# New instruction orders and banks for an eight-layer attention network with experts, its opening and its routing placed anew

## The chip, the cores and the metric

One Trainium2 chip, all 8 of its cores. Every core runs the same program on its own share of the tokens. The metric is the time on the device of the slowest core, in microseconds (us).

## The reference

The input is two sequences of 1024 tokens of 128 features. It is normalised per token, and then goes two ways whose results meet at the end.

```
xn = layernorm(x)
for i in range(8):                      # 8 layers, 16 heads of 64: 1024 channels
    Q = elu(xn @ Wq + bq) + 1;  K = elu(xn @ Wk + bk) + 1;  V = xn @ Wv + bv
    KV = sum over tokens of K * V;  sumK = sum over tokens of K
    att = Q * KV / (Q * sumK + 1e-6)    # elementwise in the 1024 channels
    x = layernorm(gelu(att @ Wo + bo) + x) * s1 + o1
    x = layernorm(gelu(gelu(x @ W1 + b1) @ W2 + b2) + x) * s2 + o2
# experts, on xn: softmax over 32 scores, 8 groups of 4, the best 4 groups, the best 4 experts in them
g = silu(sum over chosen experts of w_e * expert_e(xn) + shared(xn))
out = x_input + x * g
```

## The kernel before, in words

**Tiling.** Channels lie on the 128 partitions, tokens along the free dimension. A core holds the 1024 tokens of its sequence as two halves of 512, a (which contains its own 256 tokens) and b, because each layer's sums run over the whole sequence; the last layer is done for its own tokens alone. A layer's 1024 channels are 8 blocks, so q:0_a is the query product of block 0 for half a. Each of q, k and v is three matrix products (upper part of the weights by upper part of the state, lower by upper, upper by lower), which add up in one of the 8 banks of PSUM. A bank is filled by TensorE, read by the others and then filled anew.

**A layer.** Projections q, k, v (lines 1140 to 1160); ScalarE takes exp of k and q (lines 989, 996), VectorE makes phi_k (696), the product with v and its sum (kv, 705) and phi_q (714), and between exp_q and phi_q GpSimd applies a clipped scaling (curve_q, 1107). The sums give half_mean and with it scaled output weights (sums, half, mean, scale_wo, 717 to 755), which GpSimd adds up (wsum, 1127 to 1136) for a constant term (const, 1201 to 1213), whose bias VectorE forms in bias_y (756 to 768). ScalarE takes the logarithm and tanh of phi_q (1001, 1014), TensorE the output product (out), then come gelu_y, a norm, the up products, gelu (hidden), the down products, gelu_down and a second norm. The state is then split in state_hi and state_lo for the next layer. Next to it run the experts: three pairs a layer, from layer 1 on (pair_up, pair_tanh, pair_sigmoid, pair_silu, pair_product, later pair_weigh).

**Orders written out.** Every engine runs a list of steps, written by hand or found by a search, that repeats for each layer (PE_ORDER 234, ACT_ORDER 253, DVE_ORDER 275, POOL_ORDER 297) with a list for the last layer (PE_LAST and so on). A step whose name ends in "-" belongs to the layer before. `steps` (335) strings the lists together and leaves out of the first pass what would belong to layer -1. BANK_STEPS (308) says which fills share a bank; a fill waits for the last reader of the fill before it in its bank (`wait_bank`, 414).

**The opening.** Half a is normalised, transposed and split before the lists start. Half b and the second halves of the weights follow inside them: each engine has a table late_opening (670, 972, 1096) from the number of a step in its list to what is done before it. On VectorE these are normalise, split_weights and state_lower_part; on ScalarE the guess of 1/sqrt, the copies of the state from the banks in which it was transposed, and own_copy (962), a copy of the own tokens for the experts; on GpSimd the split of the second v weights and split_up (1070), which makes upper and lower parts of layer 0's up weights. TensorE transposes half b before step TURN_STEP (196, 1177). The two banks used for transposing are those that the lists open last (404 to 410).

**The loads.** SyncE issues them in order. After those of layer 0 it waits for split_up, and only then loads for layer 1:

```
sp.wait_ge(up_split, 1)
load_up(sp, 1)
for m in (1, 2, 0):
    for g in range(2):
        sp.wait_ge(w_split[m][g], 1)
        load_projection(sp, 1, m, g)
```

Here m is 0 for q, 1 for k, 2 for v, g the half of the columns. After that come the experts' weights w13 and the loads of the later layers. VectorE converts the loaded weights of the next layer in the steps upper_q, upper_k, upper_v (897 to 912) and split_q, split_k (914 to 919), each of which waits for the landing of its part; GpSimd makes the lower part of v (split_v) and of up (split_u).

**Routing.** The choice of experts is 40 small VectorE instructions, each of which waits for the one before by a semaphore (`routing`, 603). Five follow bias_y of layer 0; the other 35 are issued two before each VectorE step from the first norm of layer 0 on (681 to 688). TensorE turns the weights found (turn_weights) in the place of pair_spread:1 in layer 1, and VectorE copies them in the place of pair_weigh:1.

## Time and profile before

| what | value |
|---|---|
| median of 3 runs | 582.07 us (581.78 to 582.15) |
| the profiled execution | 582.13 us |
| its span, slowest core (0) | 580.1 us |
| spans of the other cores | 578.2 to 579.0 us |
| mean granted TensorE clock of the cores | 0.993 to 0.997 |
| TensorE / ScalarE / VectorE / GpSimd busy | 95% / 89% / 83% / 49% of the span |

The span runs from the first to the last instruction of the slowest core; the time of an execution is 2.0 us more. PE is TensorE's matrix products, PEld its weight loads, DVE VectorE, ACT ScalarE, POOL GpSimd, SP SyncE. L705 is line 705 of the kernel. A row of the timeline gives the start, the duration (of several merged instructions: from the first start to the last end), the engine, the line, the operation, what it writes and reads, and in brackets the idle time before it with what ended it.

### The profile page before, as it was taken

Reading aid. Unit: us, or ns where it says so; the run is one execution under the profiler, and the core shown is the slowest. Engines: PE = TensorE matmul, PEld = TensorE weight load, DVE = VectorE, ACT = ScalarE, POOL = GpSimd, SP = SyncE. Lnnn points to the kernel's source line nnn. Section 1 sums busy time; section 2 is a strip of 40 time slices with the busy share of each in tenths; the row PEclk is TensorE's granted clock in tenths of the full one; section 3 lists DMA queues with packets and bytes.
Section 4 is the critical chain, followed back from the end, with each engine's and each line's share of the span. In section 5 each row is a group of like instructions: output and inputs, shape, how many; then the busy total and the mean of one; then the engine's idle time right before and its main releaser. Section 6 shows DMA issues by size and latency. Waiting matters only on the chain.

```text
span 580.1 us, 7527 instructions; the slowest of 8 cores (578.2 to 580.1 us)
## 1 busy us (share of the span) xinstructions
PE 550.4 (95%) x2022; PEld 365.8 (63%) x2022; DVE 483.3 (83%) x1219; ACT 514.2 (89%) x793; POOL 282.9 (49%) x190
## 2 busy tenths in 40 slices
PE   7899969999999999999999999999999999999995
PEld 7576435774567755577455774567746677466784
DVE  5889696996789977999779996899968999688962
ACT  2699968899999999999999999998999989998685
POOL 2697202993139821498215972159721596213210
PEclk9899998999999999999999999999999999999999
DMA  7017004001050010140102301033000320012000
...
DMA packets 15610, 27.79 MB, mean 48 GB/s; under 512 B 2320, under 2 KB 4816, under 8 KB 15312
## 3 DMA queue, kind: packets, MB, share of 16 engines
...
q14 instruction: 26, 0.21, 0.1%
HBM read 27.14 MB, written 0.16 MB: 47 GB/s over the span
## 4 chain that ended last, share of the span: by engine, by line
ACT 35%; DVE 30%; issue 16%; PE 15%; POOL 3%; ACTq 0%; DVEq 0%; POOLq 0%
ACT L933 12%; ACT query L1014 10%; DVE phi_k L696 10%; DVE query L714 6%; DVE phi_k L705 4%; ACT y L1054 2%; ACT y L1059 2%; ACT query L1001 2%; POOL query L1107 2%; PE bank L1265 2%; PE bank L1152 2%; ACT y L1041 2%; PE bank L1269 2%; PE bank L1158 2%; PE bank L1266 2%
## 5 line engine op out<-in xcount | busy, mean ns | idle before, releaser
L1107 POOL TENSOR_SCALAR query<-query 128x512 int32<-128x512 f32 x112 | 217.2, 1959 | 45.1 <-ACT query L996 45.1
L1198 PE MATMUL bank<-query,wo_scaled 128*128 128x512 f32 (+1 forms) x240 | 105.3, 580 | 0.0
L989 ACT ACTIVATE phi_k<-bank,bias_k_steps 128x512 int32<-128x512 f32 x128 | 87.1, 688 | 14.9 <-PE bank L1158 13.8
L933 ACT ACT_TABLE_LOAD x76 | 97.5, 1283 | 1.3
L696 DVE SCALAR_TENSOR_TENSOR phi_k<-bank,bias_k,phi_k 128x512 f32<-128x512 f32 x128 | 92.2, 742 | 3.8 <-ACT phi_k L989 3.3
L996 ACT ACTIVATE query<-bank,table_f 128x512 f32<-128x512 f32 (+1 forms) x120 | 79.2, 675 | 10.8 <-PE bank L1158 10.5
L714 DVE SCALAR_TENSOR_TENSOR query<-bank,bias_q,query 128x512 f32<-128x512 f32 (+1 forms) x120 | 85.1, 724 | 1.6 <-POOL query L1107 1.5
L705 DVE CUSTOM_DVE_ANT_0 phi_k<-phi_k,bank 128x512 f32<-128x512 f32 x128 | 85.2, 679 | 1.2 <-PE bank L1158 1.0
L1064 POOL TENSOR_TENSOR wv_l<-raw_v,wv_h 128x512 fp32r<-128x512 f32 x16 | 22.7, 1416 | 114.5 <-DVE wv_h L905 113.4
L1014 ACT ACTIVATE query<-query,half_ln_c 128x512 f32<-128x512 f32 (+1 forms) x120 | 74.2, 696 | 0.3 <-DVE half_ln_c L729 0.2
L1198 PEld LDWEIGHTS bank<-query,wo_scaled 128*128 128x128 f32 x240 | 44.7, 190 | 42.0 <-issue 32.1
L1001 ACT ACTIVATE query<-query 128x512 f32<-128x512 f32 (+1 forms) x120 | 69.9, 612 | 0.9 <-DVE query L714 0.9
L1275 PE MATMUL bank<-hidden,ff 128*128 128x512 f32 (+1 forms) x120 | 55.1, 583 | 0.5
L1152 PE MATMUL bank<-state_h,wv_h 128*128 128x512 f32 x128 | 53.3, 416 | 2.2 <-DVE part_kv L705 1.0
L1152 PE MATMUL bank<-state_h,wq_h 128*128 128x512 f32 (+1 forms) x120 | 48.8, 406 | 6.3 <-DVE state_h L888 3.2
L1152 PE MATMUL bank<-state_h,wk_h 128*128 128x512 f32 x128 | 51.9, 406 | 1.4 <-DVE state_h L888 0.5
L1158 PE MATMUL bank<-state_l,wk_h 128*128 128x512 f32 x128 | 50.8, 397 | 0.1
L1158 PE MATMUL bank<-state_l,wv_h 128*128 128x512 f32 x128 | 50.8, 397 | 0.0
L1153 PE MATMUL bank<-state_h,wv_l 128*128 128x512 f32 x128 | 50.8, 397 | 0.0
L1153 PE MATMUL bank<-state_h,wk_l 128*128 128x512 f32 x128 | 50.5, 395 | 0.0
L1037 ACT ACTIVATE hidden<-bank,table_g 128x512 f32<-128x512 f32 (+1 forms) x60 | 40.1, 674 | 10.1 <-PE bank L1269 9.0
L1158 PE MATMUL bank<-state_l,wq_h 128*128 128x512 f32 (+1 forms) x120 | 47.4, 395 | 0.3
...
## 6 DMA issues: line engine op xcount, KB each, us to landing
...
```

The lines of the kernel that those rows point to most:

```text
L696: v.scalar_tensor_tensor(out=place, in0=bank_of("k", b, h)[:, :], scalar=bias_k1[:, layer, b:b + 1], in1=place.bitcast(I32), op0=ALU.add, ...
L705: v.tensor_tensor_reduce(place[:, :], place[:, :], bank_of("v", b, h)[:, :], 1.0, 0.0, ALU.mult, ALU.add, part_kv[:, h, b:b + 1]).then_inc ...
L714: v.scalar_tensor_tensor(out=place, in0=bank_of("q", b, h)[:, 0:n], scalar=bias_q1[:, layer, b:b + 1], in1=place.bitcast(I32), op0=ALU.add ...
L933: sc.preload_act_table_set(name)
L989: sc.activation(phi_k[u % RING_K][:, :].bitcast(I32), bank_of("k", b, h)[:, :], ACT.Exp, scale=1.0 / K_STEPS, bias=bias_k_steps[:, layer, ...
L1001: sc.activation(query[u % RING_Q][:, 0:n], query[u % RING_Q][:, 0:n], ACT.Ln, bias=Q_FLOOR)\
L1014: sc.activation(query[u % RING_Q][:, 0:n], query[u % RING_Q][:, 0:n], ACT.Tanh, scale=0.5, bias=half_c[:, b:b + 1]).then_inc(tanh_done, 1)
L1107: pool.tensor_scalar(place.bitcast(I32), place, 1.0, Q_STEPS, ALU.min, ALU.mult)\
L1152: pe.matmul(o, w_h[m][g][:, cols], state_h[:, at], start=True, stop=False)
L1153: pe.matmul(o, w_l[m][g][:, cols], state_h[:, at], start=False, stop=False)
L1158: pe.matmul(o, w_h[m][g][:, cols], state_l[:, at], start=False, stop=True).then_inc(ready, 1)
L1198: pe.matmul(bank_of(kind, 0, h)[:, 0:n], wg[:, b, :], query[u % RING_Q][:, 0:n], start=(b == 0), stop=(b == CB - 1)).then_inc(out_done[h], 1)
```

## The change

Four things are changed. All orders and the table of banks are new. The steps of the opening have other places in the lists: VectorE's splits of the second q and k weights stand at steps 0 and 1 and its lower part of half b's state at step 11, ScalarE's at 0, 1, 3, 8 and 13, TensorE transposes before step 6, GpSimd's split of v at step 1 and split_up at step 17. GpSimd's list is rotated: it now begins with steps of the layer before, so in the first pass steps 0 to 3 are curve_q:0_a to 3_a, steps 4 to 15 the other twelve curves of layer 0, step 16 wsum, step 17 split_v:0. The copy of the own tokens is done by GpSimd from the state, at step 16, with a semaphore of its own. And the 35 routing instructions are issued three before each of sq1_hi, norm1, sq2_hi and norm2 of layer 0, and, from the steps of layer 1 on, one before each kv and phi_q. SyncE's part is not changed. In the diff the orders of ScalarE and those of the last layer are left out, and of the others only the new text is shown.

```diff
--- before.py
+++ after.py
@@ -117,8 +117,8 @@
         consts, opened = sem("constants_ready"), sem("vector_opening_steps")
-        ln_x_ready, root_ready, upper_ready, copied = (sem(n) for n in (
-            "ln_of_input_variance", "rstd_guess", "state_upper_copied", "state_copied"))
+        ln_x_ready, root_ready, upper_ready, copied, own_copied = (sem(n) for n in (
+            "ln_of_input_variance", "rstd_guess", "state_upper_copied", "state_copied", "own_tokens_copied"))
         turned, x_own_kept, logits_ready = (sem(n) for n in ("transposed", "x_own_kept", "logits_ready"))
@@ -193,7 +193,7 @@
-TURN_STEP = 7
+TURN_STEP = 6
...
 PE_ORDER = """
+    q:0_a k:0_a k:1_a centre2_b- v:0_a q:1_a k:2_a q:2_a k:3_a q:3_a var2_b- v:1_a k:4_a q:4_a q:5_a v:2_a k:5_a
+    k:6_a v:3_a q:6_a k:7_a v:4_a q:7_a k:0_b q:0_b k:1_b q:1_b k:2_b k:3_b v:5_a q:2_b q:3_b v:6_a v:7_a k:4_b
+    q:4_b k:5_b k:6_b v:0_b q:5_b k:7_b q:6_b q:7_b v:1_b v:2_b v:3_b v:4_b v:5_b v:6_b v:7_b pre1_a out:0_a
+    out:1_a out:2_a out:3_a out:4_a out:5_a out:6_a const out:7_a out:0_b out:1_b pair_up:2- centre1_a out:2_b
+    out:3_b out:4_b var1_a pair_spread:1 out:5_b out:6_b out:7_b pair_up:0 up:0_a up:1_a up:2_a centre1_b up:3_a
+    pre2_a down:0_a var1_b down:1_a down:2_a down:3_a pair_up:1 up:0_b up:1_b centre2_a up:2_b up:3_b down:0_b
+    var2_a down:1_b down:2_b down:3_b
...
 DVE_ORDER = """
+    y2_lo_b- split_q:1- phi_k:0_a phi_k:1_a sq2_hi_b- sq2_lo_b- phi_q:0_a kv:0_a phi_k:2_a phi_k:3_a phi_q:1_a
+    kv:1_a phi_q:2_a norm2_b- phi_k:4_a state_hi_b- phi_q:3_a state_lo_b- kv:2_a phi_k:5_a phi_q:4_a phi_k:6_a
+    kv:3_a phi_q:5_a phi_k:7_a phi_q:6_a kv:4_a phi_k:0_b phi_q:7_a phi_k:1_b phi_k:2_b phi_q:0_b kv:5_a
+    phi_k:3_b phi_q:1_b kv:6_a sums:0 kv:7_a phi_q:2_b phi_k:4_b phi_q:3_b phi_k:5_b kv:0_b phi_q:4_b phi_k:6_b
+    phi_k:7_b sums:1 half:0 kv:1_b kv:2_b kv:3_b half:1 mean:0 scale_wo:0 kv:4_b kv:5_b kv:6_b kv:7_b mean:1
+    scale_wo:1 phi_q:5_b phi_q:6_b phi_q:7_b upper_q:0 upper_v:0 bias_y y1_hi_a y1_lo_a sq1_hi_a upper_v:1
+    sq1_lo_a upper_k:0 upper_q:1 split_k:0 pair_weigh:0 pair_weigh:1 norm1_a mid_hi_a mid_lo_a upper_k:1 sum1_b
+    y1_hi_b y1_lo_b pair_sigmoid:2- pair_silu:2- pair_sigmoid:0 pair_product:2- sq1_hi_b sq1_lo_b pair_silu:0
+    pair_product:0 norm1_b mid_hi_b mid_lo_b y2_hi_a y2_lo_a pair_sigmoid:1 sq2_hi_a split_q:0 sq2_lo_a
+    pair_weigh:2 split_k:1 upper_u pair_silu:1 pair_product:1 norm2_a state_hi_a state_lo_a sum2_b y2_hi_b
...
 POOL_ORDER = """
-    curve_q:0_a curve_q:1_a curve_q:2_a curve_q:3_a curve_q:4_a curve_q:5_a curve_q:6_a curve_q:7_a curve_q:0_b
-    curve_q:1_b curve_q:2_b curve_q:3_b curve_q:4_b curve_q:5_b curve_q:6_b curve_q:7_b wsum split_v:0 split_v:1
-    split_u
+    curve_q:4_a- curve_q:5_a- curve_q:6_a- curve_q:7_a- curve_q:0_b- curve_q:1_b- curve_q:2_b- curve_q:3_b-
+    curve_q:4_b- curve_q:5_b- curve_q:6_b- curve_q:7_b- wsum- split_v:0- split_v:1- split_u- curve_q:0_a
+    curve_q:1_a curve_q:2_a curve_q:3_a
...
 BANK_STEPS = [
+    "k:2_a k:4_a v:4_a v:6_a v:0_b v:4_b out:0_a pre2_a pair_up:2",
+    "q:1_a q:5_a k:1_b q:3_b v:2_b v:5_b pair_up:0 up:0_b down:0_b",
+    "q:2_a q:6_a k:2_b k:4_b q:5_b pair_spread:1 up:3_a up:3_b",
+    "q:0_a q:3_a v:3_a q:1_b k:6_b v:3_b v:7_b const up:0_a",
+    "v:0_a v:1_a k:6_a q:0_b q:4_b q:7_b out:0_b down:0_a up:1_b",
+    "k:5_a q:7_a v:5_a v:7_a q:6_b up:1_a var1_b up:2_b centre2_b",
+    "k:0_a v:2_a k:7_a k:3_b k:5_b v:1_b pre1_a centre1_b pair_up:1 var2_b",
+    "k:1_a k:3_a q:4_a k:0_b q:2_b k:7_b v:6_b var1_a up:2_a var2_a",
...
@@ -417,7 +418,7 @@
             h = (TURN_A, TURN_B).index(bank)
-            pe.wait_ge(copied, h + 2)
+            pe.wait_ge(copied, h + 1)
             pe.wait_ge(opened, mark[f"state_lower{h}"])
@@ -667,10 +668,11 @@
     statistics(1)
-    late_opening = {2: (normalise, 1), 4: (split_weights, 1, 1), 6: (split_weights, 0, 1), 9: (state_lower_part, 1)}
+    late_opening = {0: (split_weights, 0, 1), 1: (split_weights, 1, 1), 2: (normalise, 1), 11: (state_lower_part, 1)}
     v.wait_ge(opened, n_opened[0])
     next_of = routing()
+    ROUTING_AT = {"sq1_hi": 3, "norm1": 3, "sq2_hi": 3, "norm2": 3}, {"kv": 1, "phi_q": 1, "sq2_hi": 3, "norm2": 3}
     routing_on = logits_next = False
@@ -682,7 +684,7 @@
         if routing_on:
-            for _ in range(2):
+            for _ in range(ROUTING_AT[min(layer, 1)].get(kind, 0)):
                 next(next_of, None)
@@ -803,7 +805,7 @@
             if layer == 0:
-                v.wait_ge(copied, (1, 3)[h])
+                v.wait_ge(copied, h + 1)
             v.scalar_tensor_tensor(out=y[:, at], in0=state[:, at], scalar=bias, in1=y[:, at], op0=ALU.add,
@@ -850,6 +852,8 @@
         elif kind in ("norm1", "norm2"):
+            if (kind, layer, h) == ("norm2", 0, 0):
+                v.wait_ge(own_copied, 1)
 
@@ -959,9 +963,6 @@
 
-    def own_copy():
-        sc.activation(x_own_t[:, :], turn_ps[0][:, 0:OWN], ACT.Copy).then_inc(copied, 1)
-
     guess_rstd(0)
@@ -969,7 +970,7 @@
     sc.wait_ge(opened, mark["biases"])
-    late_opening = {1: (guess_rstd, 1), 2: (state_copy, 0), 4: (own_copy,), 7: (state_upper_part, 1), 10: (upper_value_weights, 1), 12: (state_copy, 1)}
+    late_opening = {0: (upper_value_weights, 1), 1: (guess_rstd, 1), 3: (state_copy, 0), 8: (state_upper_part, 1), 13: (state_copy, 1)}
 
@@ -1067,6 +1068,10 @@
 
+    def own_copy():
+        pool.wait_ge(copied, 1)
+        pool.tensor_copy(x_own_t[:, :], state[:, 0:OWN]).then_inc(own_copied, 1)
+
     def split_up():
@@ -1093,7 +1098,7 @@
     split_weights(2, 0)
-    late_opening = {4: (split_weights, 2, 1), 8: (split_up,)}
+    late_opening = {1: (split_weights, 2, 1), 16: (own_copy,), 17: (split_up,)}
 
@@ -1281,7 +1286,7 @@
                 pe.wait_ge(w13_in, 16)
-                pe.wait_ge(copied, 2)
+                pe.wait_ge(own_copied, 1)
             wait_bank(pe, fill)
```

## Rows read from the trace of the kernel before

**Rows 1.** The page, section 1: busy us (share of the span) by engine.
```profile
PE 550.4 (95%) x2022; PEld 365.8 (63%) x2022; DVE 483.3 (83%) x1219; ACT 514.2 (89%) x793; POOL 282.9 (49%) x190
```

**Rows 2.** Busy us by stretch: length, then PE, PEld, DVE, ACT, POOL; clock; DMA.
```profile
14.90:51.80 36.90, 33.34 (x130) 24.29 (x129) 32.13 (x81) 29.71 (x54) 30.55 (x19) 0.95 0.30 91
51.80:97.80 46.00, 39.87 (x117) 21.23 (x116) 35.28 (x106) 38.59 (x52) 9.74 (x8) 0.96 0.16 43
97.80:128.40 30.60, 30.23 (x128) 23.32 (x127) 29.82 (x74) 28.34 (x49) 27.90 (x15) 1.00 0.15 50
...
240.70:271.30 30.60, 30.21 (x127) 23.31 (x127) 30.46 (x76) 28.30 (x49) 28.01 (x15) 1.00 0.29 83
271.30:312.20 40.90, 39.65 (x126) 22.28 (x125) 31.73 (x76) 39.55 (x54) 10.24 (x8) 1.00 0.05 14
```

**Rows 3.** Waits of ScalarE, 51.8 to 97.8 us: total, times, longest.
```profile
ACT hidden L1037 <- PE bank L1269: 5.0, 4, 2.8
```

**Rows 4.** Timeline of ScalarE, second stretch of layer 3.
```profile
283.36 0.69 ACT L1032 ACTIVATE y<-bank,bias_y 128x512 f32<-128x512 f32 x1
...
303.01 1.38 ACT L1037 ACTIVATE hidden<-bank,table_g 128x512 f32<-128x512 f32 x2 [0.64 <-PE bank L1269]
...
312.23 0.69 ACT L996 ACTIVATE query<-bank,table_f 128x512 f32<-128x512 f32 x1
```

**Rows 5.** Timeline of VectorE and TensorE around up:0_b of layer 3.
```profile
301.23 0.75 DVE L879 SCALAR_TENSOR_TENSOR y_l<-mid,table_g,y_h 128x512 fp32r<-128x512 f32 x1
...
302.03 0.47 PE L1265 MATMUL bank<-y_h,up_h 128*128 128x512 f32 x1 [0.18 <-ACT y L1041]
```

**Rows 6.** Timeline of GpSimd, layer 0.
```profile
36.97 0.61 POOL L1072 CAST up_h<-up 128x512 fp32r<-128x512 f32 x1
37.66 1.30 POOL L1064 TENSOR_TENSOR up_l<-up,up_h 128x512 fp32r<-128x512 f32 x1
...
58.99 1.27 POOL L1133 TENSOR_TENSOR wo_scaled_sum<-wo_scaled 128x512 f32<-128x512 f32 x1 [4.10 <-DVE wo_scaled L754]
60.34 1.26 POOL L1133 TENSOR_TENSOR wo_scaled_sum<-wo_scaled_sum 128x256 f32<-128x256 f32 x2
```

**Rows 7.** Timeline of SyncE, the loads for layer 1.
```profile
38.99 0.33 SPq L140 DMA_DIRECT2D up<-in_ff  x1
...
41.27 0.91 SPq L137 DMA_DIRECT2D raw_q<-in_wqkv  x2
```

**Rows 8.** Landing of the loads of raw_q after their issue.
```profile
DMA to landing us min/median/max: 6.0/6.6/7.7
```

**Rows 9.** Timeline of VectorE, end of layer 0's projections.
```profile
58.82 2.06 DVE L714 SCALAR_TENSOR_TENSOR query<-bank,bias_q,query 128x512 f32<-128x512 f32 x3
```

**Rows 10.** Timeline of ScalarE: layer 0's gelu_y:a, layer 1's first exp.
```profile
63.80 0.69 ACT L1032 ACTIVATE y<-bank,bias_y 128x512 f32<-128x512 f32 x1
...
97.80 0.69 ACT L996 ACTIVATE query<-bank,table_f 128x512 f32<-128x512 f32 x1
```

**Rows 11.** Timeline of GpSimd and VectorE, layer 0; L535 is routing.
```profile
81.42 1.27 POOL L1064 TENSOR_TENSOR wv_l<-raw_v,wv_h 128x512 fp32r<-128x512 f32 x1 [13.99 <-DVE wv_h L905]
81.47 1.29 DVE L535 TENSOR_TENSOR more<-masked,best 128x64 f32<-128x64 f32 x1
...
83.29 0.21 DVE L535 TENSOR_TENSOR tie<-masked,best 128x64 f32<-128x64 f32 x1
83.54 0.23 DVE L535 TENSOR_TENSOR cw<-masked,best 128x64 f32<-128x64 f32 x1
83.68 0.74 DVE L865 SCALAR_TENSOR_TENSOR mid<-bank,table_g,y 128x512 f32<-128x512 f32 x1
```

**Rows 12.** Timeline of VectorE: state_l without and with GpSimd's curve.
```profile
95.83 0.75 DVE L892 SCALAR_TENSOR_TENSOR state_l<-state,table_g,state_h 128x512 fp32r<-128x512 f32 x1
...
252.16 1.07 DVE L892 SCALAR_TENSOR_TENSOR state_l<-state,table_g,state_h 128x512 fp32r<-128x512 f32 x1
```

More of the change, by code:

```diff
@@ L269, in recurrent_attention_gated_by_experts @@
[L269 to L272 removed]
+                exp_k:0_a square2_b- exp_k:1_a exp_k:2_a ln_var2_b- rstd2_b- exp_q:0_a exp_q:1_a exp_q:2_a exp_k:3_a
@@ L280, in recurrent_attention_gated_by_experts @@
-                kv:1_b kv:2_b half:0 kv:3_b mean:0 kv:4_b half:1 scale_wo:0 kv:5_b kv:6_b kv:7_b mean:1 scale_wo:1 phi_q:5_b
-                phi_q:6_b phi_q:7_b pair_weigh:0 bias_y upper_k:0 pair_weigh:1 y1_hi_a y1_lo_a upper_v:0 sq1_hi_a sq1_lo_a
-                upper_q:0 split_k:0 split_q:0 norm1_a mid_hi_a mid_lo_a sum1_b y1_hi_b upper_q:1 pair_sigmoid:2- y1_lo_b
-                sq1_hi_b sq1_lo_b upper_k:1 upper_v:1 split_q:1 norm1_b mid_hi_b mid_lo_b y2_hi_a y2_lo_a pair_silu:2-
-                pair_product:2- pair_sigmoid:0 pair_silu:0 sq2_hi_a sq2_lo_a pair_sigmoid:1 upper_u split_k:1 pair_silu:1
@@ L292, in recurrent_attention_gated_by_experts @@
-                phi_q:5_a phi_k:6_b phi_k:7_b sums:1 kv:1_b kv:2_b half:0 phi_q:6_a half:1 kv:3_b mean:0 kv:4_b phi_q:7_a
-                scale_wo:0 kv:5_b kv:6_b kv:7_b mean:1 scale_wo:1 pair_weigh:0 bias_y norm1_a mid_hi_a mid_lo_a gate
-                weigh_centre_a norm2_a
+                y2_lo_b- split_q:1- phi_k:0_a sq2_hi_b- sq2_lo_b- kv:0_a phi_k:1_a phi_k:2_a norm2_b- state_hi_b-
+                state_lo_b- phi_q:0_a kv:1_a kv:2_a phi_k:3_a phi_k:4_a phi_k:5_a phi_q:1_a kv:3_a kv:4_a phi_q:2_a
@@ L295, in recurrent_attention_gated_by_experts @@
+                phi_k:6_a phi_k:7_a phi_k:0_b phi_k:1_b phi_k:2_b kv:5_a phi_k:3_b sums:0 phi_q:3_a kv:6_a phi_k:4_b
+                phi_q:4_a kv:7_a phi_k:5_b kv:0_b phi_q:5_a phi_k:6_b phi_k:7_b kv:1_b sums:1 half:0 kv:2_b half:1 kv:3_b
+                mean:0 scale_wo:0 phi_q:6_a kv:4_b phi_q:7_a kv:5_b kv:6_b kv:7_b mean:1 scale_wo:1 pair_weigh:0 bias_y
+                norm1_a mid_hi_a mid_lo_a gate weigh_centre_a norm2_a
             """.split()
             POOL_ORDER = """
-                curve_q:0_a curve_q:1_a curve_q:2_a curve_q:3_a curve_q:4_a curve_q:5_a curve_q:6_a curve_q:7_a curve_q:0_b
```

63 lines of the change are left out of this document (24 added, 39 removed), and 8 rows, old and new, of the table BANK_STEPS.

## The prediction

> **What bounds the kernel now.** I read the page first: TensorE is busy for 550.4 of 580.1 us [rows 1], so little can be won by doing less on it, and what an order can change is waits. The profiled execution took 582.13 us, its span 580.1, and the median of three runs is 582.07, so a change in the span carries over one to one.
>
> Then I cut the span into stretches by the block of the network [rows 2]. Each inner layer has two stretches that repeat to 0.1 us. In the first (240.7 to 271.3) VectorE is busy 30.46 of 30.60 us: it sets the pace of the projections. In the second (271.3 to 312.2) ScalarE is busy 39.55 of 40.90 us: its tanh, gelu, square, logarithm and table loads form one nearly unbroken line. TensorE is busy 30.21 + 39.65 of 71.50 us there, so 1.64 us a layer is all that it lets show as idle. Layer 0 is the exception: its two stretches take 36.9 and 46.0 us. In the second ScalarE waited 5.0 us for the up products [rows 3], because VectorE does 35 small routing instructions between the norms.
>
> **The change, part by part.**
>
> *1. Routing taken out of layer 0's second stretch.* Now two routing instructions precede every VectorE step after the first norm. After the change three precede each of sq1_hi:b, norm1:b, sq2_hi:a and norm2:a of layer 0, all places where VectorE waits for ScalarE. The best estimate for layer 0 is the repeating layer: from the gelu of y:a to the first exp of the next layer it needs 312.23 - 283.36 = 28.87 us [rows 4] against 97.80 - 63.80 = 34.00 us in layer 0 [rows 10]. Gain 5.1 us, entered in the sum with part 3. Bounds: 4 (some of the 12 show) to 6.
>
> *2. The same routing put into layer 1's first stretch.* 12 of 35 are done, so 23 are left: three each at sq2_hi:b and norm2:b of layer 0, which run inside layer 1's projections, then one before each phi_q and kv, the last before kv:6_a. That is the stretch where VectorE had 29.82 of 30.60 us busy [rows 2], so they lie on the path and nothing hides them. Price: in a pair the first, on which the next depends, takes 83.54 - 83.29 = 0.25 us of VectorE and the second, which nothing waits for, 83.68 - 83.54 = 0.14 [rows 11]. Seventeen singles at 0.14 are 2.4 us, and two threes at 0.25 + 0.25 + 0.14 are 1.3: 3.7 us. On top comes GpSimd: where its weight difference of 1.27 us ran, the routing instruction beside it took 1.29 us [rows 11], and beside its curve a state_l took 1.07 us instead of 0.75 [rows 12]. The curve runs for 27.90 of these 30.60 us [rows 2]. I estimate a fifth of that 0.32 for each of the 23, which adds 1.4, and take 5.0 us. Bounds: 2.5 (the narrow ones at half the price, no contention) to 8 (0.2 us of contention each); a gain is excluded, as the stretch has no gap to fill.
>
> *3. GpSimd's split of the up weights moves from step 8 to step 17, behind wsum.* This is the step that I expect to decide. Step 8 is curve_q:0_b of layer 0; with the list rotated, step 17 is split_v:0 of layer 0, so the split comes after the three sums of the scaled Wo, which wait for scale_wo:1. TensorE does not mind, since up:0_a comes after the first norm. But SyncE waits for this split before it issues the loads of layer 1: up, then two k, two v and two q parts, in that order. VectorE wants the first q part first: the new list has upper_q:0 right behind phi_q:7_b, ahead of bias_y, and bias_y releases gelu_y:a on ScalarE, behind which the remaining tanh of half b and then everything else queue.
> The times: wsum starts at 58.99, when scale_wo:1 is done, and ends at 60.34 + 1.26 = 61.6; the split costs 0.61, then 0.08 of handing over, then 1.30 [rows 6], so it ends at 63.6 (now 38.96). SyncE issues up 0.03 us later and the first q part 41.27 - 38.99 = 2.28 us after that [rows 7], at 65.9, and such a part lands 6.6 us after its issue, 6.0 to 7.7 [rows 8]: 72.5 us. VectorE has finished phi_q:7_b at 58.82 + 2.06 = 60.9 [rows 9], and stands for 11.6 us. Then upper_q:0 and upper_v:0 (0.7 together, an estimate from the like conversion's 0.61 on GpSimd, the slower engine), and bias_y's 0.22 and 0.1 for ScalarE to start, lead to gelu_y:a at 73.5 in place of 63.80 [rows 10]: 9.7 us later. Bounds: 8.5 to 11.5.
> With part 1, the first exp of layer 1 comes at 73.5 + 28.87 = 102.4 less 0.54 (part 5), plus 0.17 for the exp of the logits, which ScalarE has in its line only here: 102.0 against 97.80, a loss of 4.2 us. TensorE stands for some 10 us and can come back at a lower granted clock: in layer 0's second stretch, which has waits of 1 to 2 us, the mean was 0.96 [rows 2]. At 1.2 instead of 2.4 GHz this is 0.04 x 46 / 0.5 = 3.7 us in the lower state, 1.8 us lost to TensorE. Behind ScalarE's line most of another such visit hides: I take 0.3, bounds 0 and 1.8.
>
> *4. The opening of half b.* The splits of the second q and k weights come before and between the first phi_k, where VectorE waits anyway, so about 1.1 us of them leaves its busy stretch; but normalise:b comes 0.8 us later for it, so do the transposes, and the state's copy is wanted by k:5_a (the last but one bank to open) instead of v:2_a. GpSimd no longer has 1.9 us of split in the middle of its curves. The first stretch of layer 0 is 36.9 us against 30.6 in a repeating layer [rows 2], so it could gain up to 6; following both lists through the first 12 VectorE steps I find the new one 0.7 us behind and then 1.1 ahead. I take -0.4, bounds -2.5 and +2. The own tokens' copy (0.4 us) leaves ScalarE, which waits there, and goes to GpSimd ahead of wsum, where that waited 4.10 us [rows 6]: nothing. If that cover went, wsum and const would be 0.4 later.
>
> *5. New banks and orders in the repeating layers.* Contents of both stretches stay as they are: nine kv, thirteen phi_q and all phi_k before sums:1, the same ScalarE line from tanh:0_a on. The one wait of size in ScalarE's line is 0.64 us before hidden:0_b [rows 4]. It is that long because up:0_b stands 0.18 us behind the expert product [rows 5], until gelu_down:a has read the bank that up:0_b now shares with down:0_a. In the new table the fill before it is pair_up:0, whose product is taken long before. Then up:0_b can follow pair_up:1 at once, and only its third product waits, for mid_lo:b, done at 301.23 + 0.75 = 301.98 [rows 5]; with that product's 0.40 hidden:0_b comes at about 302.47, 0.54 earlier. Against it, pre2_a now follows pair_up:2- in its bank and stands perhaps 0.3 us for pair_product:2-, which TensorE makes good before norm1:b. Six layers at -0.54: -3.2 us. Bounds: -1.35 each, all that ScalarE's line has of idle time (-8.1), and +0.3 each (+2). The last layer's new order: 0, plus or minus 1.
>
> Sum: 4.2 + 0.3 + 5.0 - 0.4 - 3.2 = +5.9 us on 582.1, thus **588.0 us**.
>
> **The rivals.**
> *A, routing costs nothing in layer 1*: VectorE's small instructions fill moments that the busy column hides. Against it: no wait longer than 0.6 us shows in that stretch (29.82 of 30.60). Then 588.0 - 5.0 = 583.0, and with a third of the price left 584.7. Chance 0.17.
> *B, GpSimd locks VectorE out.* Rows 11 show a whole weight difference waited out, rows 12 only 0.32 us of a curve. If every routing instruction with two inputs in SBUF (16 of the 23) waited for the end of a 1.92 us curve, half of one times its 0.91 share is 0.87 us each: 13.9 in place of 1.4, so 600.5 us. Chance 0.07. The Trainium skill, "SBUF — State Buffer", section "SBUF: two separate sides", speaks for this one and against the change: it calls the port pair that VectorE and GpSimd share a lock held for the whole instruction, taken by a VectorE operation with two SBUF inputs. The trace agrees for the weight difference and disagrees for the curve.
> *C, the other side: the new order takes out nearly every wait of the repeating layers.* Its place is TensorE's 1.64 us of idle time a layer [rows 2], its price 6 x 1.64 = 9.8 in place of 3.2: 581.4, and with part 2 at its lower bound 579. It decides from 1.5 us a layer. Against it: ScalarE's line has only 1.35 us of gaps, part of them the hundredths between one instruction and the next. Chance 0.12, of which 0.03 lies within 0.2%.
> *D, the standstill costs more*: a late landing (+1.1) and a clock visit in full (+1.5), opening +1.5: 592. Chance 0.06.
> That the change does not do what it says is no rival: the last routing instruction precedes kv:6_a of layer 1, and TensorE turns the weights after var1_a.
>
> **How the numbers follow.** The forecast has 0.58. All but C are slower: 0.58 + 0.17 + 0.07 + 0.06 = 0.88; 0.03 within 0.2% (1.2 us, about what a measurement of this kernel can tell from no change); 0.09 faster. The range 583.0 to 592.5 leaves out B and C (0.19), and takes in A, D and the bounds of parts 2 to 4.
>
> **What would show it.** In the new profile: SyncE's load of up for layer 1 near 63.6 us; a VectorE wait of 10 us or more before wq_h near 61 us, ended by a raw_q DMA; gelu_y:a of layer 0 near 73.5; ScalarE waits for hidden below 1 us in layer 0 after that; layer 1's first stretch 35 to 36 us, with routing inside; the repeating layers at 71.0 instead of 71.55 us. I am wrong if the load goes out before 50 us, if that wait is under 5 us, or if layer 1's first stretch stays under 32.

## The result and the profile after

The changed kernel takes **599.85 us** (median of six runs) against 582.09: **1.0303 times** the time before, interval 1.028 to 1.0326. The forecast was 588.0, the range ended at 592.5.

In some executions of several kernels, the one before among them, a pair of cores was granted 0.81 of the clock from about 30 to 190 us and ended 5 to 14 us later, and one chip granted every kernel less throughout (the kernel before took 596.9 us on it), both for reasons that stay open, so "undisturbed" below names executions and cores without that pair's clock.

The three undisturbed executions of the changed kernel took 598.1 to 598.6 us. In the profiled one six undisturbed cores have spans of 593 to 595 us; the slowest core before had 580.1.

The stretches of core 0 in the changed kernel, cut as in [rows 2] (length, then busy time of PE, PEld, DVE, ACT, POOL; clock; DMA):

```profile
14.50:50.30 35.80, 31.61 (x128) 24.48 (x127) 31.47 (x81) 28.72 (x51) 28.83 (x17) 0.95 0.05 17
50.30:103.60 53.30, 40.47 (x118) 21.57 (x117) 33.28 (x81) 38.78 (x53) 12.52 (x11) 0.90 0.34 98
103.60:138.80 35.20, 31.50 (x129) 23.01 (x128) 34.89 (x99) 29.00 (x49) 28.56 (x15) 1.00 0.16 44
...
251.50:282.80 31.30, 30.68 (x128) 23.32 (x127) 31.11 (x75) 29.30 (x51) 28.55 (x15) 1.00 0.20 59
282.80:323.80 41.00, 39.85 (x125) 22.31 (x125) 33.03 (x76) 39.53 (x54) 9.63 (x8) 1.00 0.11 33
```

Against [rows 2] layer 0's second stretch grew by 7.3 us (53.3 for 46.0), layer 1's first by 4.6 (35.2 for 30.6), and the repeating layer shown by 0.8 (72.3 for 71.5), where the forecast had it 0.5 shorter. Layer 0's first stretch is 1.1 shorter.

GpSimd's and SyncE's timeline of layer 0, to be read beside [rows 6] and [rows 7]:

```profile
53.88 0.43 POOL L1073 COPY x_own_t<-state 128x256 f32<-128x256 f32 x1
58.04 1.27 POOL L1138 TENSOR_TENSOR wo_scaled_sum<-wo_scaled 128x512 f32<-128x512 f32 x1 [3.73 <-DVE wo_scaled L756]
59.39 1.26 POOL L1138 TENSOR_TENSOR wo_scaled_sum<-wo_scaled_sum 128x256 f32<-128x256 f32 x2
60.72 0.61 POOL L1077 CAST up_h<-up 128x512 fp32r<-128x512 f32 x1
61.41 1.26 POOL L1065 TENSOR_TENSOR up_l<-up,up_h 128x512 fp32r<-128x512 f32 x1
```

```profile
62.70 0.33 SPq L140 DMA_DIRECT2D up<-in_ff  x1
...
64.98 0.90 SPq L137 DMA_DIRECT2D raw_q<-in_wqkv  x2
```

VectorE, at what ought to be bias_y:

```profile
57.88 2.06 DVE L716 SCALAR_TENSOR_TENSOR query<-bank,bias_q,query 128x512 f32<-128x512 f32 x3
72.33 0.43 DVE L915 TENSOR_SCALAR wq_h<-raw_q 128x512 fp32r<-128x512 f32 x1 [12.39 <-DMA raw_q<-in_wqkv]
72.67 0.42 DVE L909 CAST wv_h<-raw_v 128x512 fp32r<-128x512 f32 x1
73.00 0.21 DVE L769 TENSOR_SCALAR bias_y<-bank,table_g 128x1 f32<-128x1 f32 x1
```

ScalarE's gelu_y:a and the first exp of layer 1, for [rows 10], and ScalarE's waits from 50.3 to 103.6 us, for [rows 3]:

```profile
73.25 0.69 ACT L1033 ACTIVATE y<-bank,bias_y 128x512 f32<-128x512 f32 x1 [10.88 <-DVE bias_y L769]
...
103.61 0.69 ACT L997 ACTIVATE query<-bank,table_f 128x512 f32<-128x512 f32 x1
```

```profile
ACT y L1033 <- DVE bias_y L769: 10.9, 1, 10.9
ACT hidden L1038 <- PE bank L1274: 1.4, 2, 0.7
ACT y L1055 <- PE bank L1259: 1.1, 1, 1.1
ACT y L1047 <- PE bank L1247: 0.5, 1, 0.5
```

The chain is the forecast one, link by link: the split ends at 62.67, the load goes out at 62.70, VectorE stands 12.39 us for the first part of raw_q, the gelu starts at 73.25. After that comes what was not forecast in size. Two windows right behind the standstill (clock in the third column from the end):

```profile
69.00:80.00 11.00, 4.62 (x7) 2.22 (x8) 5.92 (x14) 6.18 (x9) 2.86 (x2) 0.53 0.97 305
80.00:104.00 24.00, 22.31 (x69) 11.93 (x68) 18.47 (x40) 21.00 (x28) 1.31 (x2) 1.00 0.16 35
```

TensorE stood with the others (it did nothing from 65 to 69.4 us) and is then granted 0.53 for 11 us, which is nearly all the lower level of 1.2 GHz. From gelu_y:a to the first exp it is 30.36 us, where the forecast had 28.50 (102.0 - 73.5).

In the repeating layers the line to look at is one of VectorE's smallest instructions, the addition of 128x4 sums in the step sums:0, beside GpSimd's curves (four merged, so each starts 1.90 us behind the last; the third at 275.1):

```profile
275.19 0.58 DVE L723 TENSOR_TENSOR sum_k<-part_k 128x4 f32<-128x4 f32 x1
```

```profile
271.32 7.63 POOL L1112 TENSOR_SCALAR query<-query 128x512 int32<-128x512 f32 x4
```

In the kernel before it took 0.20 us, beginning 0.43 us into a curve:

```profile
266.41 3.81 POOL L1107 TENSOR_SCALAR query<-query 128x512 int32<-128x512 f32 x2 [0.56 <-ACT query L996]
...
266.84 0.20 DVE L721 TENSOR_TENSOR sum_k<-part_k 128x4 f32<-128x4 f32 x1
```

And in the second stretch VectorE's upper_k:0 runs beside GpSimd's lower part of v, which the earlier upper_v:1 has released:

```profile
299.74 1.50 DVE L915 TENSOR_SCALAR wk_h<-raw_k 128x512 fp32r<-128x512 f32 x1
301.16 0.41 DVE L915 TENSOR_SCALAR wq_h<-raw_q 128x512 fp32r<-128x512 f32 x1
```

```profile
299.30 1.66 POOL L1065 TENSOR_TENSOR wv_l<-raw_v,wv_h 128x512 fp32r<-128x512 f32 x1 [4.76 <-DVE wv_h L909]
```

upper_k:0 is held up: such a conversion takes 0.42 us alone. GpSimd's instruction is held up too, 1.66 us for 1.27 alone, where sq1_lo:a, with two inputs in SBUF, had begun 0.16 us ahead of it.

The gap ahead of hidden:0_b did shrink, from the 0.64 of [rows 4] to 0.23:

```profile
314.60 1.39 ACT L1038 ACTIVATE hidden<-bank,table_g 128x512 f32<-128x512 f32 x2 [0.23 <-PE bank L1274]
```

### The profile page after: what moved, and what is told of

It is laid out like the page before. It is cut to its first block, busy times and chain, and to the rows that moved or that the text cites. A ratio compares the mean times of both kernels' runs of the same rounds, so it can differ in the third digit from the quotient of the medians.

```text
span 600.7 us, 7529 instructions; the slowest of 8 cores (593.1 to 600.7 us)
## 1 busy us (share of the span) xinstructions
PE 567.5 (94%) x2022; PEld 380.8 (63%) x2022; DVE 495.4 (82%) x1219; ACT 520.0 (87%) x792; POOL 283.7 (47%) x191
## 4 chain that ended last, share of the span: by engine, by line
PE 38%; DVE 29%; ACT 16%; issue 13%; DMA 1%; POOL 1%; SPq 0%; DVEq 0%; ACTq 0%; POOLq 0%
DVE phi_k L698 7%; PE bank L1280 6%; ACT query L1015 6%; DVE query L716 6%; PE bank L1157 5%; PE bank L1163 5%; PE bank L1158 5%; PE bank L1203 5%; DVE phi_k L707 4%; ACT L937 4%; DVE wk_h L915 2%; PE bank L1274 2%; PE bank L1270 1%; PE bank L1271 1%; ACT query L1002 1%
## 5 line engine op out<-in xcount | busy, mean ns | idle before, releaser
L1203 PE MATMUL bank<-query,wo_scaled 128*128 128x512 f32 (+1 forms) x240 | 113.6, 619 | 0.0
L1203 PEld LDWEIGHTS bank<-query,wo_scaled 128*128 128x128 f32 x240 | 47.0, 201 | 47.1 <-issue 36.0
L1065 POOL TENSOR_TENSOR up_l<-up,up_h 128x512 fp32r<-128x512 f32 x8 | 10.2, 1273 | 133.3 <-DVE up_h L904 133.2
L1280 PE MATMUL bank<-hidden,ff 128*128 128x512 f32 (+1 forms) x120 | 57.6, 606 | 0.0
L1157 PE MATMUL bank<-state_h,wq_h 128*128 128x512 f32 (+1 forms) x120 | 50.4, 420 | 5.3 <-DVE state_h L892 2.4
L1157 PE MATMUL bank<-state_h,wv_h 128*128 128x512 f32 x128 | 53.3, 417 | 1.4 <-DVE query L716 1.4
L1158 PE MATMUL bank<-state_h,wk_l 128*128 128x512 f32 x128 | 51.9, 406 | 0.0
L1158 PE MATMUL bank<-state_h,wq_l 128*128 128x512 f32 (+1 forms) x120 | 48.1, 401 | 0.0
```

Source lines behind the costliest of these rows:

```text
L1157: pe.matmul(o, w_h[m][g][:, cols], state_h[:, at], start=True, stop=False)
L1158: pe.matmul(o, w_l[m][g][:, cols], state_h[:, at], start=False, stop=False)
L1203: pe.matmul(bank_of(kind, 0, h)[:, 0:n], wg[:, b, :], query[u % RING_Q][:, 0:n], start=(b == 0), stop=(b == CB - 1)).then_inc(out_done[h], 1)
L1280: ins = pe.matmul(bank_of(kind, 0, h)[:, 0:width(layer)], ff2[:, b, :], hidden[:, b, tokens(layer, h)], start=(b == 0), stop=(b == FB - 1))
```

## The experiments

**1. The split early again.** The changed kernel with

```diff
-late_opening = {1: (split_weights, 2, 1), 16: (own_copy,), 17: (split_up,)}
+late_opening = {1: (split_weights, 2, 1), 8: (split_up,), 16: (own_copy,)}
```

> The changed kernel with one thing undone: GpSimd splits the up weights before curve_q:0_b again instead of behind wsum. Theory (the late split holds back SyncE's loads of layer 1, VectorE stands for raw_q, and TensorE's clock stays low after it): the up load of layer 1 goes out near 40 us instead of 62.7, VectorE's wait for raw_q is gone, gelu_y:a of layer 0 starts near 64 instead of 73.3, and the stretch from there to the first exp of layer 1 takes 28.5 to 29.0 us instead of 30.4. Layer 1 then begins near 92.7 instead of 103.6, the low clock behind the standstill is gone, and the time falls by 11 us to 587 (1.008 of the kernel before). Rival (the new order of layer 0 itself is slow and the loads hide part of it): gelu_y:a comes after 67 us, and the time stays above 592.

Measured: up goes out at 40.34, gelu_y:a starts at 64.85, the first exp of layer 1 at 93.35, so 28.5 us apart. Of ScalarE's waits for TensorE in between, only the 1.4 us for hidden are left. The one undisturbed execution of five took 587.4 us (ratio with the others 1.0178, 1.0109 to 1.0247), so the reading rests on the stretches, and these are as the theory has them. Layer 0's first stretch is 38.0 us for 35.9, the split lying between the curves again.

**2. The split late, the loads first.** SyncE's order alone:

```diff
-sp.wait_ge(up_split, 1)
-load_up(sp, 1)
 for m in (1, 2, 0):
     ...
+sp.wait_ge(up_split, 1)
+load_up(sp, 1)
```

> The changed kernel with the split of the up weights left where the change put it, behind wsum; only SyncE's order differs: the k, v and q loads of layer 1 are issued before it waits for that split, and the up load after them. Theory (what cost time is that the loads stand in SyncE's line behind the wait): the same as with the early split within 1 us, gelu_y:a of layer 0 near 64, about 587 us. Rival (it is the work of the split on GpSimd beside VectorE at 60 us, or the later wsum, or the late up weights): little comes back, gelu_y:a after 70 us, above 595 us.

Measured: 586.0 us, ratio 1.0063 (1.0047 to 1.008). The first q parts go out at 18.8 us, gelu_y:a starts at 63.6, the second stretch takes 41.1 us instead of 53.3. The up load still goes out late, at 63.84, and nobody misses it. So it was the place in SyncE's queue, not the split's work. The changed kernel pays **12 us** for it: counted from the start of the stretch gelu_y:a comes 10.6 us later, and from there to the first exp it takes 1.6 us more (30.4 for 28.7).

**3. The routing back.** The early split, and `for _ in range(2)` before every step, as before:

> The early split, and with it the routing as in the kernel before: two instructions ahead of every VectorE step from the first norm of layer 0 on. Theory (each place costs about the same: some 4.2 us in layer 1's first stretch against some 5 us in layer 0's second): layer 1's first stretch falls from 35.5 to 31.2 us, layer 0's second stretch grows by 5, ScalarE waits for hidden of layer 0 some 4 to 5 us, and the time is 0.5 to 1 us above that of the early split alone. Rival (routing in layer 1 costs more than it frees in layer 0, since GpSimd's curve runs beside it): the time falls by 2 us or more.

Measured: layer 1's first stretch 31.3 us for 35.2, layer 0's second 43.3 for 40.6. The one undisturbed execution of each took 586.6 and 587.4, and the two stretches give a gain of 1.2, where a loss of 0.5 to 1 was expected: in these orders the old placement costs layer 0 2.7 us more than the new one, not 5.

**4. upper_v:1 later.** The early split, and in VectorE's order

```diff
-y1_lo_a sq1_hi_a upper_v:1 sq1_lo_a upper_k:0
+y1_lo_a sq1_hi_a sq1_lo_a upper_k:0
...
-sq1_hi_b sq1_lo_b pair_silu:0
+sq1_hi_b sq1_lo_b upper_v:1 pair_silu:0
```

> The early split, and VectorE's upper_v:1 moved two steps later, behind sq1_lo:a. Theory (in the changed kernel upper_v:1 finishes so early that GpSimd starts the lower part of v while VectorE does upper_k:0, which takes 1.50 us instead of 0.42; norm1:a comes 0.45 us later and hidden:0_a waits 0.37): upper_k:0 takes 0.4 to 0.6 us, the gap ahead of hidden:0_a is below 0.1 us in layers 2 to 6, the second stretch falls from 41.1 to 40.7 us, and the time falls by 1.5 to 2.5 us against the early split alone. Rival (the slow instruction hides, ScalarE's line is bound elsewhere): another instruction beside GpSimd's becomes as long, and the time is the same within 0.5 us.

The text above has upper_v:1 behind sq1_lo:a. The kernel that ran, here and in experiments 10 to 14, has it behind sq1_lo:b, 19 steps later than the changed kernel. Whether the shorter move would do was not run.

Measured: second stretches of 40.7 us instead of 41.1 in layers 2 to 6. In the profiled execution the undisturbed cores have spans of 581.0 to 581.6 us, where the early split alone had 583 to 585. The conversions of raw_k (duration ns min/median/max) in the changed kernel and here:

```profile
L915 DVE TENSOR_SCALAR wk_h<-raw_k x14: 418/955/1505, 78.8 to 521.6; 128x512 fp32r<-128x512 f32 x14
```

```profile
L916 DVE TENSOR_SCALAR wk_h<-raw_k x14: 419/420/422, 69.3 to 509.4; 128x512 fp32r<-128x512 f32 x14
```

**5. The exchange of banks in the kernel before.**

```diff
-"k:0_a q:2_a q:6_a k:4_b q:6_b const up:2_a var1_b up:1_b"
+"k:0_a q:2_a q:6_a k:4_b q:6_b const up:2_a var1_b up:0_b up:3_b"
-"k:4_a q:7_a v:5_a q:5_b up:0_a down:0_a up:0_b up:3_b var2_a var2_b"
+"k:4_a q:7_a v:5_a q:5_b up:0_a down:0_a up:1_b var2_a var2_b"
```

> The kernel before with its orders untouched and one exchange in its table of banks: up:0_b goes behind var1_b and up:3_b behind up:0_b, and up:1_b takes the place behind down:0_a; so up:0_b no longer shares a bank with down:0_a. Theory (the 0.64 us ahead of hidden:0_b in each repeating layer is this bank's wait for gelu_down:a, and ScalarE's line sets the second stretch): that gap falls to about 0.1 us, the second stretch from 40.9 to 40.4 us in six layers, the first stays at 30.6, and the time falls by 3 us to 579. It would also show that this gain could be had without the changed orders, whose repeating layer takes 72.3 us. Rival (another wait takes the gap's place, such as that for mid_lo:b or for the next square): the gap moves to hidden:1_b or square2:a, and the time is within 0.5 us of before.

This, the first of 6, and 7 ran on the chip with the lower clock (596.9 us for the kernel before), so only differences within it count, and they are taken up at full clock in 6 and 8. Measured: 594.3 us, 2.6 below. The second stretch is 40.6 us on its less affected die, where the two other variants, with the old banks, have 41.0.

**6. The split late in the old orders.** `8: (split_up,)` becomes `17: (split_up,)` in the kernel before:

> The kernel before with one part of the change alone: GpSimd's split of the up weights moved from step 8 to step 17, behind wsum and split_v:0's place. Theory (the gate on SyncE's loads): the up load of layer 1 goes out near 61 to 64 us, the first k part 0.9 us later or more; in this order VectorE's first need of a landed part is upper_k:0, two steps before y1_hi:a, so it waits there near 69 to 71 us, gelu_y:a having started already; ScalarE then waits for the norm, and the first exp of layer 1 comes 4 to 8 us later than before. GpSimd's curves of half b are free of the split, which gives back 0 to 2 us. 585 to 590 us. Rival (the place of the first need is all: only with upper_q:0 ahead of bias_y does a late split cost anything): within 1 us of before.

Measured on that chip: 600.0 us, 3.1 above. Once more elsewhere:

> The kernel before with the late split alone, once more: on the first chip, whose granted clock was lowered in every run of every kernel, it was 3.1 us slower than the kernel before. Theory (its first need of a late load is upper_k:0, behind bias_y, so the delay is some 5 us and part of it falls into waits of ScalarE that layer 0 has anyway): gelu_y:a of layer 0 1 us earlier than before, the first exp of layer 1 3 to 4 us later, 585 to 586.5 us. Rival (the clock behind the standstill costs more where it is otherwise full): 588 us or more.

The one undisturbed execution of four took 583.4 us, 1.3 above, less than the theory gave. The load goes out at 61.49, but VectorE's waits are short:

```profile
65.04 0.43 DVE L911 TENSOR_SCALAR wk_h<-raw_k 128x512 fp32r<-128x512 f32 x1 [3.02 <-DMA raw_k<-in_wqkv]
...
68.73 0.43 DVE L905 CAST wv_h<-raw_v 128x512 fp32r<-128x512 f32 x1 [2.20 <-DMA raw_v<-in_wqkv]
```

Here the first need is a k part, which is issued first, and gelu_y:a has gone ahead at 61.6. The same late split costs 1 us in these orders and 11 in the new ones (598.3 for the 587.4 of experiment 1). By the two traces what differs is which load the first consumer wants and who stands behind that consumer. Moving upper_q:0 alone, which would show it, was not run.

**7. The routing spread in the old orders.** The changed kernel's ROUTING_AT in the kernel before:

> The kernel before with one part of the change alone: its routing spread over two layers as the change has it, three instructions ahead of each sq1_hi, norm1, sq2_hi and norm2 of layer 0, then one ahead of each kv and phi_q. Theory: ScalarE's wait for hidden of layer 0 falls from 5.0 us to below 2, layer 0's second stretch from 46.0 to 41 or 42 us, layer 1's first stretch rises from 30.6 to 34.5 to 35; both together -0.5 us, so 581.5. Rival (the routing beside GpSimd's curves costs more than it frees): the sum is +1 us or more.

Measured: 593.6 us, 3.3 below the 596.9 of that chip. The second stretch of layer 0 is 41.8 us, layer 1's first 34.3 where 31.2 is normal there. That is more gain than expected. Why stays open.

**8. Both.** Experiments 5 and 7 together, on a chip with its full clock:

> The kernel before with the exchange of banks and the changed kernel's spread of the routing (three at a time in layer 0, then one ahead of each kv and phi_q of layer 1). Theory (the parts add up): layer 0's second stretch 41.8 us instead of 46, layer 1's first stretch 34.3 instead of 30.6, six second stretches 0.4 shorter: 582.2 - 4.2 + 3.7 - 2.7 = 579 us. Rival (they overlap, as both end the same waits of ScalarE in layer 0): 580.5 us or more.

Measured: **578.32 us**, ratio 0.9934 (0.9921 to 0.9947). The parts add up: 40.9 and 34.3 us in the two stretches, 40.5 instead of 40.9 in the second ones. Core 0:

```profile
51.80:92.70 40.90, 38.04 (x117) 20.61 (x116) 33.22 (x83) 38.49 (x53) 10.12 (x8) 1.00 0.17 51
92.70:127.00 34.30, 32.09 (x128) 22.81 (x127) 33.39 (x97) 28.73 (x50) 27.70 (x15) 1.00 0.13 39
```

**9. The routing in VectorE's waits, old orders.** Experiment 5 with a table by step, pair_spread:1 behind out:7_b and pair_weigh:1 behind mid_lo_a:

```diff
+ROUTING_AT = {("sq1_hi", 0, 1, None): 5, ("norm1", 0, 1, None): 3, ("sq2_hi", 0, 0, None): 6, ("norm2", 0, 0, None): 3,
+              ("phi_k", 1, 0, 0): 3, ("bias_y", 1, None, None): 4, ("y1_hi", 1, 0, None): 6, ("sq1_hi", 1, 0, None): 5}
```

> The kernel before with the exchange of banks, and its 35 routing instructions placed by the gaps of VectorE: 17 ahead of sq1_hi:b, norm1:b, sq2_hi:a and norm2:a of layer 0, 3 ahead of the first phi_k of layer 1, and 15 in layer 1's second stretch, ahead of bias_y, y1_hi:a and sq1_hi:a, where VectorE waits 1.30, 0.73 and 1.44 us; TensorE turns the weights after out:7_b, VectorE copies them after mid_lo:a. Theory (routing costs nothing where VectorE waits anyway, and the exchange gives 0.44 us a layer): layer 0's second stretch 41.5 to 42.5 us, layer 1's first stretch 30.6 to 31, its second up to 0.5 longer, second stretches 40.5, and the time 575 us, 7 below the kernel before. Rival (a place in which a wait shows is not free, since the instruction behind is released late): layer 1's second stretch grows by 2 us or more, and the time stays above 577.5.

Measured: **576.8 us**, ratio 0.9908 (0.9894 to 0.9922). Layer 1's first stretch is 30.9 us, its second 40.6. The 1.8 us short of the theory lie in the second stretches, 40.8 us here and 40.5 in experiment 8: pair_spread:1 and pair_weigh:1 stand later here in every layer, and which of them costs it was not separated.

**10. The phase of one addition.** The changed kernel with the loads first, upper_v:1 as it ran in 4, and

```diff
-kv:6_a sums:0 kv:7_a
+kv:6_a kv:7_a sums:0
```

> The changed kernel with the loads of layer 1 first, upper_v:1 behind sq1_lo:a, and one more exchange: sums:0 comes behind kv:7_a instead of ahead of it, so that it starts 0.6 us later, in the middle of a curve of GpSimd instead of in its first 0.1 us. Theory (a short VectorE instruction with both inputs in SBUF is held up by 0.2 to 0.4 us if it starts with a GpSimd instruction, and not in the middle of one): sums:0 takes 0.40 us instead of 0.78, and the first stretch of layers 2 to 6 falls from 31.2 to 30.9 us. Rival (the whole curve slows it, or these orders do otherwise): sums:0 stays at 0.7 or more, and the first stretch at 31.2. With the second stretches at 40.7 the time is 582.5 to 583.5 by the theory, 584 to 585 by the rival.

Measured: **579.39 us**, ratio 0.9955 (0.9941 to 0.9969), 6.6 below experiment 2. The first stretch falls from 31.2 to 30.3 us, three times what was expected, and the time is 3 us below the theory's: sums:1, whose result ends the stretch, also no longer meets the start of a curve. The addition by itself, then all sixteen of them (duration ns min/median/max) in this kernel, in the changed one, and in the one before:

```profile
262.85 0.16 DVE L724 TENSOR_TENSOR sum_k<-part_k 128x4 f32<-128x4 f32 x1
...
L724 DVE TENSOR_TENSOR sum_k<-part_k x16: 154/162/267, 44.6 to 547.9; 128x4 f32<-128x4 f32 x16
```

```profile
L723 DVE TENSOR_TENSOR sum_k<-part_k x16: 151/576/580, 43.6 to 566.0; 128x4 f32<-128x4 f32 x16
```

```profile
L721 DVE TENSOR_TENSOR sum_k<-part_k x16: 150/164/572, 47.3 to 552.1; 128x4 f32<-128x4 f32 x16
```

The repeating layer is now 71.0 us:

```profile
238.60:268.90 30.30, 29.90 (x126) 22.96 (x125) 30.12 (x75) 28.74 (x49) 27.80 (x15) 1.00 0.21 61
268.90:309.60 40.70, 39.88 (x127) 22.90 (x126) 32.58 (x77) 39.58 (x56) 10.02 (x8) 1.00 0.12 33
```

**11. The same with the routing back.**

> The same, and with it the routing as in the kernel before, two instructions ahead of every VectorE step from the first norm of layer 0 on. Theory (with the early split this gave 1.1 us in one look): layer 1's first stretch 30.9 to 31.3 us instead of 35.4, layer 0's second 43.5 to 44 instead of 41.1, so the time is 1 to 2 us lower than without it, 581 to 582 us: then what is left of the changed kernel is as fast as the kernel before. Rival: the two placements are worth the same, within 0.3 us.

Measured: **577.75 us**, ratio 0.9925 (0.991 to 0.9941), 1.6 below experiment 10: layer 1's first stretch 30.4 us for 35.3, layer 0's second 44.0 for 41.1. The level is lower than the text gave, as 10's was.

**12. The routing in VectorE's waits, new orders.** Experiment 10 with

```diff
+ROUTING_AT = {("sq1_hi", 0, 1, None): 6, ("norm1", 0, 1, None): 4, ("sq2_hi", 0, 0, None): 6, ("norm2", 0, 0, None): 3,
+              ("bias_y", 1, None, None): 2, ("y1_hi", 1, 0, None): 7, ("sq1_hi", 1, 0, None): 7}
```

> The changed kernel with the loads of layer 1 first, upper_v:1 and sums:0 each moved, and the 35 routing instructions placed by VectorE's waits: 6, 4, 6 and 3 ahead of sq1_hi:b, norm1:b, sq2_hi:a and norm2:a of layer 0, then 2, 7 and 7 ahead of bias_y, y1_hi:a and sq1_hi:a of layer 1. Theory (routing is free where VectorE waits): against the same kernel with the change's own placement (579.4 us) layer 1's first stretch falls from 35.3 to 30.4 us, layer 0's second stretch grows by less than 0.5 and layer 1's second by less than 0.5, so 574.5 to 575.5 us, below both kernels and below the best so far, 576.8. Rival (sixes and sevens run over their waits): the two stretches grow by 1 us each or more, 576.5 or above.

Measured: **574.56 us**, ratio 0.9874 (0.9851 to 0.9896). Layer 0's second stretch and layer 1's two, core 0:

```profile
50.10:91.20 41.10, 38.45 (x118) 20.66 (x117) 35.97 (x89) 38.69 (x53) 12.34 (x11) 1.00 0.30 88
91.20:121.90 30.70, 30.27 (x127) 23.28 (x126) 30.53 (x76) 28.77 (x50) 27.51 (x15) 1.00 0.16 51
121.90:162.60 40.70, 39.33 (x125) 22.19 (x124) 34.73 (x88) 39.38 (x54) 10.01 (x8) 1.00 0.14 40
```

All 35 cost about 1 us together: 0.4 each in 30.7 and 41.1 against the stretches of a repeating layer, and 0.3 in 40.7, as layer 1's second stretch takes 40.4 us in experiments 10 and 11, which have no routing in it.

**13. A second addition of phase.** Experiment 12 with

```diff
-norm2_b- phi_k:4_a state_hi_b-
+norm2_b- state_hi_b- phi_k:4_a
```

> The same with one exchange: state_hi:b straight behind norm2:b, ahead of phi_k:4_a. It now starts within 0.1 us of a curve of GpSimd and takes 0.90 us; there it would start 0.5 us into one, near its end. Theory (only the start counts): it takes 0.73 us, and the first stretch falls by 0.17 us in each inner layer, 0.9 to 1.0 us in all. Rival (an instruction that runs over the end of a curve into the next is held too, as sq2_hi:b at 0.67 us may show): it takes 0.85 us or more and the time is the same within 0.3 us.

Measured: **574.30 us**, ratio 0.9868 (0.9846 to 0.9891), the lowest median of this study. state_hi:b started together with a curve (both at 261.37) in the changed kernel and took 0.90 us, and takes 0.60 here:

```profile
261.37 0.90 DVE L892 TENSOR_SCALAR state_h<-state,table_g 128x512 fp32r<-128x512 f32 x1
```

```profile
243.78 0.60 DVE L894 TENSOR_SCALAR state_h<-state,table_g 128x512 fp32r<-128x512 f32 x1
```

The first stretch falls by 0.15 to 0.2 us in layers 2 to 6, near what the theory says; of these 0.8 us the time shows 0.3. Layer 0's first stretch is 35.9 us on some cores and 37.6 on others, the last layer's 25.7 or 27.2, and the slowest core is one that has a long one. That scatter, of both kernels, hides gains under 1 us. "Only the start counts" does not hold, though: with no curve beside it state_hi:b takes 0.49 us, and in the kernel before, where it begins 1.5 us into a curve and runs into the next one, 0.73.

**14. The standstill alone.** The changed kernel as it is, with only the two exchanges of experiment 10:

> The changed kernel with its late split and its order of loads, and only the two exchanges upper_v:1 and sums:0. Theory (the standstill costs 9.9 us of delay and 2 us of low clock, beside the repeating layers): layer 0's second stretch 53 us, the repeating layers 71.0 instead of 72.3, so 579.4 + 11.9 = 591.3 us, 6.5 to 7.5 us below the changed kernel's 598 to 600. Rival (the standstill and the slower repeating layers are not independent): above 594 or below 588.

Measured: 598.3 us, ratio 1.0278 (1.0252 to 1.0303). On the undisturbed cores 4 to 7 of the profiled execution the spans are 587.2 to 588.8 us, against 574.9 to 576.3 in experiment 10: 12.4 us, with a first stretch of 30.3 us in the repeating layers and this one in layer 0:

```profile
50.40:103.50 53.10, 40.70 (x118) 21.56 (x117) 33.37 (x81) 38.77 (x53) 12.19 (x11) 0.90 0.34 99
```

With the 2.0 us between span and time the slowest of these gives some 590.8 us, an estimate, and the theory had 591.3. The two faults are independent and add up.

Experiment 2 was also run once more on the chip of 5: 600.0 us, 3.1 above the kernel before, where it was 3.7 in 2.

## Why the prediction was wrong

Taken on core 0, whose rows it used: the span grew from 580.1 to 594.0 us, +13.9 where +5.9 was forecast. Up to the first exp of layer 1 it is +5.8 for a forecast of +4.1 (parts 1, 3 and 4), in layer 1's first stretch +4.6 for +5.0 (part 2), and from there to the end +3.5 for -3.2 (part 5). So most of the miss is part 5.

- **Part 5, the repeating layers: the step that failed most.** The words were "contents of both stretches stay as they are", and a term of -0.54 a layer was all that stood in the sum. Layers 2, 3, 4 and 6 grew by 0.7 us each, 0.6 in the first stretch and 0.1 in the second, layer 5 by 0.2 and the last by 0.7; layer 1's second stretch fell by 0.2. The contents stayed nearly as they were: split_q:1 came into the first stretch with 0.73 us, pair_product (0.39) and pair_weigh (0.34) left it. What had no price was the phase against GpSimd, that is, how long after the start of a GpSimd instruction a VectorE instruction begins. Counted from start to start on core 4, sums:0 and sums:1 rose from 0.95 to 1.46 us together, sq2_hi:b from 0.45 to 0.70, state_hi:b from 0.65 to 0.82, and state_lo:b fell from 0.97 to 0.66: +0.62, the whole growth of that stretch. In the second stretch upper_k:0 took 1.1 us more beside GpSimd, and with that gone it is 40.7 us for 41.1. Three of these were moved in experiments 4, 10 and 13, and each time the instruction became shorter and so did the stretch.
- **The bank exchange of part 5 did what was said, and the total of 71.0 us was luck.** The gap ahead of hidden:0_b fell by 0.41 of the 0.54 forecast, and in the old orders the exchange gives 0.4 us a layer (experiments 5 and 8). With two collisions gone the repeating layer takes 71.0 us, the forecast's number, but made up otherwise: 0.3 us less in the first stretch and 0.2 less in the second, where all 0.54 were to come from the second.
- **Part 3, the late split: right in mechanism and delay, short in what follows.** Forecast: load near 63.6, VectorE standing 11.6 us, gelu_y:a at 73.5. Found: 62.70, 12.39, 73.25. Two errors cancel in that: the load went out 0.9 us earlier than forecast, and the first raw_q part was there 7.3 us after its issue instead of 6.6. Experiments 1 and 2 show that the gate on SyncE's queue is the cause. But the first exp came at 103.6, not 102.0. The second step that failed is "I take 0.3": it was 1.9 (30.36 for 28.50 from gelu_y:a to the first exp), just past its bound of 1.8. The clock fell for 11 us, not for a short visit, and it met the start of ScalarE's line, where little hides it: ScalarE has two waits for TensorE, 1.1 and 0.5 us, that are not there without the standstill.
- **Part 1, the relief of layer 0: right in the level, only in part for its reason.** Without the standstill gelu_y:a to the first exp takes 28.5 us (experiment 1), as forecast. ScalarE's waits for hidden fell from 5.0 to 1.4, not below 1. But the 5.1 us were put down to the routing alone. In the new orders its old placement costs 2.7 to 2.9 us more (experiments 3 and 11), so about 2 of the 5 came from the orders. In the old orders the routing and the banks together give the 5.1 (experiment 8).
- **Part 2, routing in layer 1: right in mechanism, 4.0 for 5.0 in size.** Layer 1's first stretch is 35.2 us in the changed kernel where the repeating layers have 31.2. The other 0.6 of the 4.6 is part 5's. It falls by 3.9 us when the routing goes in experiments 1 and 3, and by 4.9 in 10 and 11. Rivals A and B fall with it: it is not free, and no whole curve is waited out. Of the 23 instructions two were held up, to 0.62 us each; the others took 0.15 to 0.29.
- **Part 4, the opening: right in sign on half of the cores.** Core 0 gains 1.1 us where 0.4 was taken. Four of the eight cores have 37.3 us or more and no gain.
- **The rest of the 17.8 us.** Before, one core was 1.1 us behind all others and set the time. After, the slowest core of an undisturbed execution has a span of 596.0 to 596.5 us, some 2 above these 594.0, with a longer opening or last layer, and the median of six, which takes in the pair's clock, is some 1.5 above the undisturbed ones.

Row 12 held the warning: a state_l of 1.07 us started 0.1 us into a curve, one of 0.75 us did not. I read it as a price of all instructions beside curves, a fifth of 0.32 us each, and applied it to the routing only. It is the price of few, and any new order draws anew which ones. Counted over nine of these kernels and all cores, each of 111 state_l that began within the first 0.1 us of a curve took 1.06 to 1.09 us, and each of 342 that began more than 0.5 us into one 0.73 to 0.75. The phi_k and phi_q steps, which read a bank of PSUM, took 0.72 to 0.76 us wherever they began. The page "SBUF — State Buffer" of the Trainium skill, section "SBUF: two separate sides", has the pair of ports held for a whole instruction; in this case a curve of 1.92 us held the addition up by 0.41 at its start, and by 0.04 us 0.43 us into it. The weight difference of GpSimd does fit it: upper_k:0, started 0.44 us into it, ended 0.28 us behind it.
